# A graph network on one core: dense node layers moved from the edge-preparation stage into the propagation passes

### Which function is being tuned?

```python
x = ln(x + gcn_two_layers(x))       # self loops included
x = ln(x + appnp(x))                # 10 steps: h = 0.9 * norm_dst * sum(h[src] * norm_src) + 0.1 * h0
x = ln(x + message_passing(x))      # 3 layers: relu(concat(x, agg) @ upd_w[l] + upd_b[l])
x = ln(x + edge_softmax(x))
```

### What does the change do?

The dense layers leave the edge-preparation stage, which keeps its gathers, multiply, transposes and scan (now with four banks for each of its two transposes). They become 200 units of 500 nodes (tiles of 128 x 250) that run inside the nine propagation passes, one unit started per iteration: 24 in each of the first eight passes, 8 in the ninth. A unit is a chain of 16 front steps and 15 rear steps; iteration t runs the front of unit t and the rear of unit t - 1. In every half of an iteration each engine takes its edge steps first and its dense steps after them.

```diff
-        with stage(dense_ops + edge_ops, ["nidx", "got", "gotx", "nx", "maskw"],
-                   ["nkept", "x0kept", "tabkept", "totkept"]) as (block, S, sbt, pst):
+        with stage(edge_ops, ["nidx", "got", "gotx", "maskw"], ["x0kept", "tabkept", "totkept"]) as (block, S, sbt, pst):
...
+    # propagation pass, VectorE
+                        scale(0, 0)
+                        scale(0, 1)
+                        add(0, 0)
+                        add(0, 1)
+                        scan(0, 0)
+                        scan(0, 1)
+                        if front:
+                            hold(dve, (S["front"], front_at(t, 1)))
+                            nc.vector.tensor_copy(Xt[:], psV[:, 0:UW]).then_inc(S["front"], 1)
+                        if rear:
+                            hold(dve, (S["rear"], rear_at(t - 1, 7)))
+                            nc.vector.scalar_tensor_tensor(out=Yr[:], in0=psC[:, 0:UW], scalar=1.0, in1=Sr[:], ...)
+                        scale(1, 0)
+                        scale(1, 1)
+                        add(1, 0)
+                        add(1, 1)
+                        scan(1, 0)
+                        scan(1, 1)
+                        # front 12: X2 after front 11; rear 13: Hr after rear 12
+                        # front 16: Hm after front 15; rear 15: On after rear 14
...
+    # TensorE (fr, re: one matmul step of a unit's front or rear, 250 columns a matmul)
+                        flips(0, 0)
+                        flips(0, 1)
+                        backs(0, 0)
+                        backs(0, 1)
+                        # front 1: two transposes of Xn into psV
+                            re(1, psC, (Wu1[:, 2, :], Hm))
+                            fr(3, psA, (W1b[:], Xt))
+                            re(3, psC, (center[:], X2), (center[:], Hr))
+                            fr(5, psA, (W2b[:], Ha))
+                            re(5, psW, (avg[:], Qr))
+                            fr(7, psA, (center2[:], Xt), (center[:], Hb))
+                        flips(1, 0)
+                        flips(1, 1)
+                        backs(1, 0)
+                        backs(1, 1)
+                            fr(9, psV, (avg[:], Qa))
+                            re(10, psW, (avg[:], Qr))
+                            fr(13, psV, (Wu1[:, 0, :], X2))
+                        # rear 14: two transposes of Hr into psW
+                            fr(15, psV, (Wu1[:, 1, :], Ha))
...
+    # ScalarE
+                        turned(0)
+                            re(2, Hr, psC, ACT.Relu, BU + 2)
+                            fr(4, Ha, psA, ACT.Relu, B1)
+                            re(4, Qr, psC, ACT.Square, BZ)
+                            fr(6, Hb, psA, ACT.Relu, B2)
+                            re(6, Sr, psW, ACT.Ln, BEPS)
+                            re(7, Sr, Sr, ACT.Exp, BZ, -0.5)
+                            fr(8, Qa, psA, ACT.Square, BZ)
+                        turned(1)
+                            re(9, Qr, Yr, ACT.Square, BC)
+                            fr(10, Sa, psV, ACT.Ln, BEPS2, (1.0 + ALPHA) ** 2 + EPS)
+                            fr(11, Sa, Sa, ACT.Exp, BZ, -0.5)
+                            re(11, Sr, psW, ACT.Ln, BEPS)
+                            re(12, Sr, Sr, ACT.Exp, BZ, -0.5)
+                            fr(14, Ha, psV, ACT.Relu, BU)
...
+            with nc.Fori(0, APPNP_STEPS // 2 - 1) as k:
+                appnp_pass(B_res, 0, 1, k * (2 * per_pass), per_pass)
+                appnp_pass(B_res, 1, 0, k * (2 * per_pass) + per_pass, per_pass)
+            appnp_pass(B_res, 0, 1, (APPNP_STEPS - 2) * per_pass, left, totT[0])
```

More of the change, by code:

```diff
@@ L38 @@
 CREDIT = 4
+UP = 125
+UW = 2 * UP
+UN = 4 * UP
+FRONT, REAR = 16, 15
 def build(nc, x, src, dst, edge_attr, W1, b1, W2, b2, msg_w, msg_b, upd_w, upd_b,
@@ L611, in _ @@
                                 ).then_inc(S["gotx"][u], 16)
[L613 to L626, removed]
                 def sup_rows(v, n):
@@ L710, in _ @@
                             sp.wait_ge(S[c][u], kept_at(NS // 2))
[L712 to L761, removed]
-                    edge_flip(1, 1)
-                    mm("mc", psM, Wu1[:, 2, :], Xt, "hb")
-                    edge_turn(1, 0)
-                    mm("ce3", psM, center[:], Y, "y3")
-                    edge_turn(1, 1)
-                    variance("va3", Y, "sq3", "ln2", "ln3")
-                    variance("va4", H, "sq4", "ln3", "ln4")
-                    for u, h, pp, jj, W in units:
-                        hold(pe, (S["x4"], made(t, u, h)))
-                        for j in range(jj):
-                            last = nc.tensor.transpose(psM[u][h][0:pp, j * P:(j + 1) * P],
-                                                       H[:, u, h, 0:W].rearrange("f (p j) -> f j p", j=jj)[:, j, :], ident[:])
-                        last.then_inc(S["back"], 1)
@@ new lines, in _ @@
+                    with pe.Fori(0, NS // 2) as t:
+                        for u in range(2):
+                            for h in range(2):
+                                hold(pe, (S["scaled"], made(t, u, h)), (S["scanned"], freed2(t, u, h)),
+                                     (S["raw_out"], freed2(t, u, h)))
+                                for j in range(QJ):
+                                    last = nc.tensor.transpose(psF[u][h][:].rearrange("f (p j) -> f j p", j=QJ)[:, j, :],
+                                                               GX[:, u, h * QJ + j, :], ident[:])
+                                last.then_inc(S["flipped"], 1)
+                            for h in range(2):
+                                hold(pe, (S["scanned"], made(t, u, h)), (S["turn_read"], freed2(t, u, h)))
+                                for j in range(QJ):
+                                    last = nc.tensor.transpose(
+                                        psG[u][h][:, j * D:(j + 1) * D],
+                                        ST[D:P, u, h * HALF:(h + 1) * HALF].rearrange("f (p j) -> f j p", j=QJ)[:, j, :],
+                                        ident[D:P, D:P])
+                                last.then_inc(S["turned"], 1)
@@ new lines, in _ @@
+                    with act.Fori(0, NS // 2) as t:
+                        for u in range(2):
+                            for h in range(2):
+                                hold(act, (S["flipped"], made(t, u, h)), (S["x0kept"][u], kept_at(t)))
+                                nc.scalar.copy(XS[:, u, h * HALF:(h + 1) * HALF], psF[u][h][0:D, :]).then_inc(S["raw_out"], 1)
+                            for h in range(2):
+                                hold(act, (S["turned"], made(t, u, h)), (S["tabkept"][u], kept_at(t)))
+                                nc.scalar.copy(SR[:, u, h * QJ:(h + 1) * QJ, :],
+                                               psG[u][h][:, 0:QJ * D].rearrange("p (j d) -> p j d", d=D)
+                                               ).then_inc(S["turn_read"], 1)
@@ L899, in _ @@
                     nc.vector.memset(ST[D:P, 1, SUP - 1:SUP], 0.0)
-                    with dve.Fori(0, TT) as t:
-                        iteration_dve(dve, t, every)
-                    iteration_dve(dve, TT, final)
+                    with dve.Fori(0, NS // 2) as t:
+                        for u in range(2):
+                            hold(dve, (S["got"][u], t * (32 * QJ) + 32 * QJ))
+                            nc.vector.tensor_copy(RES[:, :, bass.DynSlice((2 * t + u) * 2 * QJ, 2 * QJ)],
+                                                  T[:, u].rearrange("p q f -> p f q")).then_inc(S["copied"], 1)
+                            for h in range(2):
+                                hold(dve, (S["gotx"][u], t * (32 * QJ) + 32 * QJ))
+                                q = slice(h * QJ, (h + 1) * QJ)
+                                nc.vector.tensor_tensor(GX[:, u, q, D:P], GX[:, u, q, 0:D],
+                                                        T[:, u, q, 0:1].to_broadcast([P, QJ, D]), ALU.mult
+                                                        ).then_inc(S["scaled"], 1)
+                            for h in range(2):
+                                prev = ST[D:P, u, HALF - 1:HALF] if h else ST[D:P, 1 - u, SUP - 1:SUP]
+                                hold(dve, (S["maskw"][u], t * 16 + 16), (S["flipped"], made(t, u, h)),
+                                     (S["scanned"], made(t, u, h) - 1), (S["turned"], freed2(t, u, h)),
+                                     (S["totkept"][u], kept_at(t)))
+                                nc.vector.tensor_tensor_scan(
+                                    out=ST[D:P, u, h * HALF:(h + 1) * HALF], data0=KF[D:P, u, h * HALF:(h + 1) * HALF],
+                                    data1=psF[u][h][D:P, :], initial=prev, op0=ALU.mult, op1=ALU.add).then_inc(S["scanned"], 1)
                     dve.wait_ge(S["copied"], NS + CREDIT)
@@ L935, in tab_rows, with appnp_pass @@
                 .rearrange("p s h e -> p (s h) e")
```

(190 more changed lines are left out.)

197 lines of the change are left out of this document (25 added, 172 removed).

### What does the profiler show before the change?

How to read it: one execution, slowest core, us unless ns; L and a number is a source line. 1 busy time by engine, 2 the same in 40 slices (tenths; PEclk the granted TensorE clock), 3 DMA queues, 4 the chain that set the end, 5 groups by cost and what they waited for, 6 DMA issues and landing times. The chain is left out here.

```text
span 12555.0 us, 154012 instructions
## 1 busy us (share of the span) xinstructions
PE 6654.6 (53%) x22761; PEld 3713.7 (30%) x22761; DVE 6514.6 (52%) x9541; ACT 3625.4 (29%) x6305; POOL 7972.5 (64%) x7620
## 2 busy tenths in 40 slices
PE   6667777544664333333333333334767777676454
PEld 3333333322342222222222222222334434333222
DVE  7734444587885433433333343334764444455787
ACT  1145555322552000000000000002543333354554
POOL 6744444576666776777767677776656656564565
PEclk9878888756775555555555555556878878888666
DMA  3333333577774222222222222235776666565222
GB/s 62 61 75 68 66 65 68 115 210 200 219 219 113 65 61 60 65 61 65 61 61 65 61 64 61 63 91 127 209 194 175 179 162 178 173 206 186 89 99 77
DMA packets 1251436, 1412.22 MB, mean 112 GB/s; under 512 B 678109, under 2 KB 875259, under 8 KB 1251000
## 3 DMA queue, kind: packets, MB, share of 16 engines
q1 hardware_dynamic: 832920, 1029.04, 27.9%
q0 software_dynamic: 243264, 233.94, 10.7%
q10 hardware_dynamic: 175200, 148.74, 3.7%
HBM read 879.18 MB, written 536.54 MB: 113 GB/s over the span
## 5 line engine op out<-in xcount | busy, mean ns | idle before, releaser
L968 POOL DMA_INDIRECT G<-tab,I x3600 | 3429.6, 953 | 1349.5 <-issue 1040.5
L1217 POOL DMA_INDIRECT G<-tab,I x2400 | 2757.3, 1149 | 1457.2 <-issue 758.6
L1010 PE MATMUL psT<-ident,M 128*64 128x128 f32 x3600 | 848.8, 417 | 2594.4 <-DVE M L990 1375.6
L1028 ACT COPY SR<-psB 128x256 f32<-128x256 f32 x900 | 335.1, 372 | 4426.3 <-PE psB L1016 4426.3
L983 DVE TENSOR_TENSOR M<-G,a_src 128x256 f32<-128x256 f32 x900 | 364.2, 424 | 2336.8 <-DMA G<-tab,I 2335.5
L998 DVE TENSOR_TENSOR_SCAN ST<-K,ST,psT 64x512 f32<-64x512 bf16 x900 | 1144.6, 1272 | 543.4 <-PE psT L1010 436.6
L1010 PEld LDWEIGHTS psT<-ident,M 128*64 128x64 f32 x3600 | 558.0, 167 | 2764.6 <-issue 2665.0
L1016 PE MATMUL psB<-ident,ST 64*128 64x64 f32 x3600 | 639.7, 329 | 678.5 <-issue 678.5
L603 POOL DMA_INDIRECT T<-node_table,I x400 | 396.4, 991 | 756.6 <-DMA I<-src_get 555.8
L1253 PE MATMUL psT<-ident,G 128*128 128x128 f32 x2400 | 495.7, 380 | 604.5 <-issue 403.3
L1227 POOL DMA_INDIRECT out_y<-SR,IO x400 | 551.2, 1378 | 410.0 <-issue 362.8
(11 more groups left out here) (223 smaller groups left out, 13191.2 us busy)
## 6 DMA issues: line engine op xcount, KB each, us to landing
tab<-SR ACTq DMA_DIRECT2D x450, 256.0 KB
X<-state_X SPq DMA_DIRECT2D x200, 512.0 KB, 6.4
G<-tab,I POOLq DMA_INDIRECT x6000
tab<-SR SPq DMA_DIRECT2D x300, 256.0 KB
TOT<-totT SPq DMA_DIRECT2D x300, 256.0 KB, 4.4
state_X<-XO SPq DMA_DIRECT2D x150, 512.0 KB
totT<-ST SPq DMA_DIRECT2D x250, 256.0 KB
K<-maskF SPq DMA_DIRECT2D x450, 128.0 KB, 3.0
```

What stands on the lines that cost most here:

```text
L968: nc.gpsimd.indirect_dma_start(out=G[:, u, q, :], out_offset=None, in_=tin[:, :], in_offset=bass.IndirectOffsetOnAxis(ap=I[:, u, q:q + 1], ...
L1010: last = nc.tensor.transpose(psT[h][0:D, :].rearrange("f (p j) -> f j p", j=QJ)[:, j, :], M[:, h * QJ + j, :], ident[:])
L1217: nc.gpsimd.indirect_dma_start(out=G[:, u, q, D:P], out_offset=None, in_=tab[tab_in][:, :], in_offset=bass.IndirectOffsetOnAxis(ap=I[:, u, ...
```

### How long did it take before?

| | before |
|---|---|
| median of 3 runs | 12534.46 us (12534.38 to 12544.85) |
| profiled execution: own time, span | 12556.72 us, 12555.0 us |
| busy PE / DVE / ACT / POOL | 53% / 52% / 29% / 64% |
| 1400 to 1600 us (edges prepared with dense layers): PE busy, granted clock | 156.53 us, 0.85 |
| 6000 to 6200 us (propagation): PE busy, granted clock | 60.24 us, 0.50 |

### What was expected?

Dense layers were taken to limit the preparation, gathers the passes, then a three-engine chain the passes: 12534 - 650 + 1107 = about 12990 us, range 12500 to 13450, slower by over 0.2% at 0.83.

### Did it help?

Run time went up by 5.6%.

| | before | after |
|---|---|---|
| median | 12539.65 us (4 runs) | 13242.15 us (4 runs) |
| ratio to before, 95% interval | | 1.0559 (1.054 to 1.0577) |
| span of the profiled execution | 12555.0 us | 13234.6 us |

The kernel became slower by 702 us. The two traces say where, stage by stage; the stages are cut at the first gather or at the memset that opens a stage, and the last column adds up to the difference of the spans.

What follows compares the result with a forecast made beforehand.

Steps and rivals of the forecast that it cites:

- The preparation stage falls back to its gathers and gives back about 650 us: Edge preparation without dense layers: 800 gathers x 1.24 = 995 us and about 10 us of ends, down from 1655 us.
- An iteration of a pass is no longer set by GpSimd, but by the chain through three engines: Propagation passes: dense steps chained through three engines exceed the 7.8 us gap, so iterations outgrow the gathers' 19.9 us.
- 12.2 us of edge work, 5.5 to 7.5 us of dense steps in the first half, 6 to 7.5 us in the second; 24 to 27 us, likeliest 25.3: One pass iteration: edge work in series with both halves' dense chains takes 24 to 27 us, where it was 19.9.
- instead of 1107: Propagation passes: some 205 iterations carrying units, each going from 19.9 to 25.3 us, add 1107 us.
- up to 0.85 us was counted: Dense chain in the passes: a 250-column matmul takes 0.45 us, up to 0.85 at the passes' half clock.
- The clock should rise a little: TensorE in the passes: a slightly higher clock was the reason for 25.3 us as likeliest within 24 to 27.
- The strongest way to the other side was a full clock, with iterations near 21.5 us: Passes: full TensorE clock and rear steps hidden in front's waits lose only 330 us, total 12215; faster by over 0.2%: 0.14.

### Why was the prediction right, and what was mis-sized?

The kernel became slower (13242 us, ratio 1.0559) because the dense layers were hung in series behind the edge steps of the propagation passes: an iteration that took 19.9 us, the time of its 16 gathers, takes 26.9 us (27.3 in most), and over the nine passes that adds 1396 us, twice the 692 us that the edge preparation gave back. That the order is the cause is shown by a run in which the same steps stood in another order in the engines' programs: 11916 us, 5% below the kernel before. The clock rose in that run too, but the shorter matmuls can make at most about half of its gain, and a run in the old order at a clock as high (0.72 over the passes, against 0.69) took 13105 us.

- *The preparation stage falls back to its gathers and gives back about 650 us.* Right: 691.5 us. Its 800 gathers now take 1003 us with almost nothing but issue between them. That the dense layers had held them up is argued from this; the stage's added banks came with the same edit.
- *An iteration of a pass is no longer set by GpSimd, but by the chain through three engines.* Right. Asking for the gather indices earlier moved GpSimd's idle time and left the time at 13247 us. The Trainium skill says, in "Perfetto Trace Analysis", section "Engine Utilization": "In a well-optimized kernel, at least one of the engines should approach full utilization." The trace agrees in the negative: in this stretch the busiest engine, TensorE, had 66%. It also shows a limit to the reading: in the reordered run, where DVE waits for the gathers again, GpSimd is busy for 71% of the eight passes.
- *12.2 us of edge work, 5.5 to 7.5 us of dense steps in the first half, 6 to 7.5 us in the second; 24 to 27 us, likeliest 25.3.* The mechanism was right, the size of the dense chain too small: 11.7 us of edge work, 7.2 and 8.0 us of dense steps, together 26.9. The nine passes became 1396 us longer instead of 1107. That is 289 us too little; the preparation, which gave back 42 us more than forecast, took some of it back, by chance, and the result stands 250 us above the forecast. The mis-sized term is mainly the matmul of 250 columns at the lower clock: up to 0.85 us was counted, and six matmuls of the chain took 1.04 to 1.17 us. (Its reader followed after 0.1 us where 0.3 was counted: in one iteration of the trace of the kernel after, a matmul of 1.17 us starts at 32.49 and ends at 33.66, and its reader starts at 33.76.) In the second half the term also missed what stands ahead of a dense step on its own engine, about half a microsecond: in the same iteration the variance matmul runs from 28.96 to 30.16, but its Ln starts at 30.79, because ScalarE first makes the copy of the edge tile, issues its store and squares the rear's tile. The Trainium skill, "PSUM — Partial Sum Buffer", section "Engine vs sequencer instructions", states that the queue of ScalarE is strictly first in, first out; the trace agrees, with the Square at 30.38 and the Ln behind it. How the excess divides between the two is not measured. Moving the variance and the Square, Ln and Exp steps of the second half ahead of the copies, alone, gave about 648 us, more than this half microsecond per iteration is worth: the steps then ran in the waits of the edge steps, and at a higher clock.
- *The clock should rise a little.* It rose from 0.50 to 0.59 in the window from 6000 to 6200 us, 0.57 over the eight passes, so it stayed at the lower level, 1.2 GHz, most of the time. Matmuls of 250 columns took 1.04 to 1.20 us at that level and 0.58 to 0.69 at the upper, and of the first half's chain the rear's first matmul (1.05), the first front matmul (1.17) and both center matmuls (1.08 and 1.04) fell on the lower one; the estimate of 0.45 to 0.85 us for such a matmul was short at both ends.
- *The strongest way to the other side was a full clock, with iterations near 21.5 us.* Raising the clock over the passes from 0.57 to 0.72 with idle matmuls took only 137 us off. What brought iterations of 20.6 us on the mean was the order. In the full new order the clock rose to 0.69 by itself, and TensorE was busy for 668 us less in the first eight passes, which became 1288 us shorter: so at least 620 us of that are the order's alone, and up to 668 us the clock's. With only the steps of the iteration's first half moved the eight passes became 684 us shorter while TensorE was busy for only 281 us less. What a full clock would give in the old order is not measured. Worked out from the matmul lengths in the trace it would save at most some 3.5 us per iteration (an estimate: six chain matmuls at 0.5 us less each, and 0.5 us in the edge transposes, which took 1.89 us at the lower level and 1.04 at the upper), 700 us in all: about back to the time before, not to 11916 us.

What the prediction never asked is whether another order was possible. The waits in which the dense steps could have run were in the trace of the kernel before, where TensorE stands still for 0.71 and 0.79 us behind DVE's scans of 1.27 us, and for 5.30 us between the edge steps of two halves:

```profile
6033.77 1.89 PE L1010 MATMUL psT<-ident,M 128*64 128x128 f32 x8 [5.30 <-issue]
6034.99 1.27 DVE L998 TENSOR_TENSOR_SCAN ST<-K,ST,psT 64x512 f32<-64x512 bf16 x1 [0.98 <-PE psT L1010]
...
6036.36 0.71 PE L1016 MATMUL psB<-ident,ST 64*128 64x64 f32 x4 [0.71 <-issue]
```

And the program order of the change shows a variance in the second half whose input (ScalarE's Square, front 8) is made before the edge steps of its half.

### What carries over to other kernels?

When independent work is moved into the idle time of a loop that another engine limits, add up the chain, not the busy shares: the moved work is free only if each of its steps can start inside a wait of the old work on its own engine. Putting all old steps first and all new ones behind them made the two chains run in series here; putting each new step ahead of the next wait of the old ones let them overlap here, with no work removed. An idle gap ahead of the former bottleneck engine can then be a mere consequence: here, asking for that engine's inputs earlier left the time where it was (13247 against 13242 us).

### What did the runs show of the hardware?

- GpSimd's gathers set the pace at 71 to 76% busy: 0.94 us each and 0.30 us of issue between them. It was 72% over the eight passes of the kernel before and 71% in the reordered ones, where DVE waits for the gathers, and 76% in the preparation after the change (151 of 200 us). Full use of this engine by gathers doesn't show as 9 tenths in the profile.
- The granted clock followed the order of the instructions: the same 11776 matmul instructions of the eight passes had 0.57 in one order, with TensorE busy for 64% of the time, and 0.69 in the other, with 67%.
